# Weight chunks loaded in four spaced transfers, and stores of h issued and awaited piece by piece

## What was changed

Each weight chunk is loaded in four transfers of a quarter of its columns. They wait for the same event as before plus 0, 4, 8 and 12 windows in stage 1, and plus 0, 2, 4 and 6 visits in stage 2. The stores of h get one semaphore for each piece: piece 0 is issued after 11 windows have been placed, piece 1 after 15, the others after 16. Placing a window of the chunk after next waits only for the pieces that the window covers (one for window 0, two from window 1, three from 3, four from 5, five from 7), and the copy of the bounds waits for the last. Bytes and the number of columns in a row of a transfer are as before.

```diff
@@ -61,6 +61,16 @@
 
 
 XORDER, XREADY = tile_order()
+
+
+def placed_by(q):
+    if q == 5:
+        return NW
+    return min(NW, E + (PIECES[q][1] * 128 - 1) // (CAP // 2 + 1))
+
+
+def pieces_under(w):
+    return sum(a * 128 < (w + 1) * CAP for a, _ in PIECES[:5])
 
 
 def tile_parts(i):
@@ -229,7 +239,7 @@
     dma_base = [sem(f"dma_base{i}") for i in range(3)]
     dma_rb = [sem(f"dma_rb{i}") for i in range(8)]
     dma_ring = [sem(f"dma_ring{i}") for i in range(4)]
-    dma_h = [sem("dma_h0"), sem("dma_h1")]
+    dma_h = [[sem(f"dma_h{i}_{q}") for q in range(6)] for i in range(2)]
     dma_hp = [sem("dma_hp0"), sem("dma_hp1")]
     dma_y = sem("dma_y")
     dma_bl = sem("dma_bl")
@@ -300,6 +310,9 @@
         piece_end[n] = m + 1
     NV = len(visits)
 
+    def h_stored(c, q):
+        return dma_h[c % 2][q], 16 * (c // 2 + 1)
+
     with nc.Block() as blk:
         @blk.tensor
         def _(t):
@@ -415,7 +428,7 @@
             def window(c, w, wt):
                 n = c * NW + w
                 if w == 0:
-                    t.wait_ge(dma_ring[c % 4], 16 * (c // 4 + 1))
+                    t.wait_ge(dma_ring[c % 4], 64 * (c // 4 + 1))
                 if c == 0:
                     t.wait_ge(v_xw, (XREADY[w] + 1) // 2)
                     t.wait_ge(a_xw, XREADY[w] // 2)
@@ -453,7 +466,7 @@
                     t.wait_ge(dma_hp[n % 2], 16 * (n // 2 + 1))
                     first = v
                     for k in ks:
-                        t.wait_ge(dma_ring[k % 4], 16 * (8 + k // 4 + 1))
+                        t.wait_ge(dma_ring[k % 4], 64 * (8 + k // 4 + 1))
                 if m >= 4:
                     t.wait_ge(v_y, m - 3)
                 pr = PSB[m % 4]
@@ -747,6 +760,9 @@
 
             def place_h(c, w):
                 n = c * NW + w
+                if c >= 2:
+                    for q in range(pieces_under(w - 1) if w else 0, pieces_under(w)):
+                        v.wait_ge(*h_stored(c - 2, q))
                 v.wait_ge(a_h, n + 1)
                 if n >= 1:
                     v.wait_ge(v_hc, n)
@@ -754,6 +770,8 @@
 
             def copy_bounds(c):
                 v.wait_ge(v_hc, (c + 1) * NW)
+                if c >= 2:
+                    v.wait_ge(*h_stored(c - 2, 5))
                 for b in range(NB):
                     v.tensor_copy(hst[c % 2][:, b * 128:(b + 1) * 128],
                                   hst[c % 2][:, ds(hb[b], 128)]).then_inc(v_bc, 1)
@@ -766,8 +784,6 @@
                     place_h(0, XREADY.index(n - 3))
             copy_bounds(0)
             for c in range(1, NC):
-                if c >= 2:
-                    v.wait_ge(dma_h[c % 2], 96 * (c // 2))
                 for w in range(NW):
                     place_h(c, w)
                 copy_bounds(c)
@@ -778,8 +794,8 @@
             for m, (vi, ks, n) in enumerate(visits):
                 v.wait_ge(pe_y, m + 1)
                 if m in first_visit and vi == 26:
-                    v.wait_ge(dma_h[0], 96 * 16)
-                    v.wait_ge(dma_h[1], 96 * 16)
+                    for q in range(6):
+                        v.wait_ge(*h_stored(NC - 1, q))
                 mk = mask[:, vi:vi + 1]
                 if vi >= NT:
 
@@ -820,13 +836,14 @@
                 return ap.rearrange("p (a n) -> p a n", a=4)
 
             def load_chunk(r):
-                if r >= 4 and r < 36:
-                    g.wait_ge(pe_h, (r - 3) * NW)
-                elif r >= 36:
-                    g.wait_ge(pe_y, last_visit[r - 36])
                 src = d_w1[r] if r < NC else d_w2[r - NC]
-                g.dma_start(row4(ring[:, (r % 4) * 8192:(r % 4 + 1) * 8192]),
-                            row4(src)).then_inc(dma_ring[r % 4], 16)
+                for i in range(4):
+                    if r >= 4 and r < 36:
+                        g.wait_ge(pe_h, min((r - 3) * NW + 4 * i, NC * NW))
+                    elif r >= 36:
+                        g.wait_ge(pe_y, min(last_visit[r - 36] + 2 * i, NV))
+                    g.dma_start(ring[:, (r % 4) * 8192 + i * 2048:(r % 4) * 8192 + (i + 1) * 2048],
+                                src[:, i * 2048:(i + 1) * 2048]).then_inc(dma_ring[r % 4], 16)
 
             g.wait_ge(dma_x[11], 16)
             g.dma_start(row4(wvm), row4(d_wv)).then_inc(dma_wvo, 16)
@@ -894,15 +911,15 @@
                 sy.dma_start(d_base[tt * 128:(tt + 1) * 128, :], x_tile(tt)).then_inc(
                     dma_base[0 if tt < 8 else 1 if tt < 15 else 2], 16)
             for c in range(NC):
-                sy.wait_ge(v_hc, (c + 1) * NW)
                 for q, (a, b) in enumerate(PIECES):
+                    sy.wait_ge(v_hc, c * NW + placed_by(q))
                     if q == 5:
                         sy.wait_ge(v_bc, (c + 1) * NB)
                         h0 = 0
                     else:
                         h0 = HB + a * 128
                     sy.dma_start(d_h[q][:, c, :],
-                                 hst[c % 2][:, h0:h0 + (b - a) * 128]).then_inc(dma_h[c % 2], 16)
+                                 hst[c % 2][:, h0:h0 + (b - a) * 128]).then_inc(dma_h[c % 2][q], 16)
 
             for r, (g, ks) in enumerate(ROUNDS):
                 for i in range(2):
@@ -911,9 +928,10 @@
                         sy.wait_ge(pe_y, piece_end[n - 2])
                     for c in (ks[-1], ks[-1] - 1):
                         if c >= 0:
-                            sy.wait_ge(dma_h[c % 2], 96 * (c // 2 + 1))
+                            sy.wait_ge(*h_stored(c, q))
                     if n == 0:
-                        sy.wait_ge(dma_h[0], 96 * 16)
+                        for k in range(6):
+                            sy.wait_ge(*h_stored(NC - 2, k))
                     nt = PIECES[q][1] - PIECES[q][0]
                     sy.dma_start(hp[n % 2][:, 0:len(ks) * nt * 128].rearrange("p (k n) -> p k n", k=len(ks)),
                                  d_h[q][:, ks[0]:ks[-1] + 1, :]).then_inc(dma_hp[n % 2], 16)
```

## What the kernel has to compute

```python
xn = _layernorm(x)                      # x is (8, 2048, 1024), one batch element on each core
logits = einsum('bth,eh->bte', xn, router_w)
vals, idx = top_k(logits, 2); wts = softmax(vals)
h1 = gelu(einsum('bth,efh->btef', xn, w1) + b1)       # w1 is (8, 4096, 1024)
eo = einsum('btef,ehf->bteh', h1, w2) + b2            # w2 is (8, 1024, 4096)
ffn = sum(take_along_axis(eo, idx) * wts)
out = x + attn(xn) + ffn
```

## Where the time went without the edit

| | |
|---|---|
| time, median of 3 runs | 1703.3 us (1689.52 to 1729.97) |
| profiled execution | 1709.62 us |
| its slowest core's span (core 0) | 1707.8 us |
| spans of cores 0 to 3 | 1707.8, 1673.4, 1680.1, 1695.4 us; granted clock 0.864 to 0.877 |
| spans of cores 4 to 7 | 1682.2, 1673.0, 1700.8, 1680.7 us; granted clock 0.781 to 0.795 |
| core 0, busy | PE 1213.9 us (71%), DVE 863.0 us (51%), ACT 393.7 us (23%) |
| core 0, matmuls of stage 1 (L428) | 4096, busy 488.0 us, idle before 171.1 us |
| core 0, matmuls of stage 2 (L470) | 2496, busy 560.9 us, idle before 60.5 us |
| core 0, landing of one w1 chunk | 19.0 us (median) |
| core 0, landing of one store of h | 17.8 to 18.7 us (median) |

### Profiler output for the unedited kernel

How to read it: one execution, slowest core, us unless ns; L and a number is a source line. 1 busy time by engine, 2 the same in 40 slices (tenths; PEclk the granted TensorE clock), 3 DMA queues, 4 the chain that set the end, 5 groups by cost and what they waited for, 6 DMA issues and landing times.

```text
span 1707.8 us, 25266 instructions; the slowest of 8 cores (1673.0 to 1707.8 us)
## 1 busy us (share of the span) xinstructions
PE 1213.9 (71%) x7754; PEld 756.0 (44%) x7770; DVE 863.0 (51%) x1432; ACT 393.7 (23%) x615; POOL 153.9 (9%) x197
## 2 busy tenths in 40 slices
PE   2739766767677977776777398999999999994000
PEld 1413344666666866665666143444444444440000
DVE  5603221223222222232222597989899999996017
ACT  6400043445444544464444000000000000000000
POOL 1151154000000000000000000000000000000330
PEclk9979876888888988888888799999999999996555
DMA  9908587887887988787887457888888889847999
GB/s 255 198 1 210 151 137 136 148 181 163 175 193 160 186 163 157 156 171 162 174 186 160 109 118 155 189 190 189 185 196 191 191 192 194 193 124 235 318 263 372
DMA packets 74231, 308.57 MB, mean 181 GB/s; under 512 B 10103, under 2 KB 35319, under 8 KB 65664
## 3 DMA queue, kind: packets, MB, share of 16 engines
q0 software_dynamic: 20256, 170.56, 54.6%
q1 hardware_dynamic: 53856, 136.40, 24.6%
HBM read 366.78 MB, written 78.69 MB: 261 GB/s over the span
## 4 chain that ended last, share of the span: by engine, by line
DMA 41%; PE 35%; DVE 8%; SPq 6%; ACT 3%; another core or an unknown queue 3%; issue 3%; DVEq 1%; POOL 0%; ACTq 0%
PE P L470 19%; DMA h<-big 14%; DMA hr<-h 11%; PE P L428 10%; DMA h<-hr 9%; DMA ring<-xn,rows 4%; PE P L369 3%; SPq L904 3%; DMA ring<-base 3%; DVE big L796 2%; SPq L929 2%; DVE big L793 2%; DVE ring L806 1%; DVE ring L804 1%
## 5 line engine op out<-in xcount | busy, mean ns | idle before, releaser
L428 PE MATMUL P<-big,ring 128*128 128x0 bf16 x4096 | 488.0, 285 | 171.1 <-ACT big L535 165.5
L470 PE MATMUL P<-ring,hr 128*128 (+1 forms) x2496 | 560.9, 385 | 60.5 <-DMA hr<-h 26.8
L428 PEld LDWEIGHTS P<-big,ring 128*128 x4096 | 416.2, 102 | 239.2 <-ACT big L535 169.4
L796 DVE SCALAR_TENSOR_TENSOR big<-P,mask,big 128x1024 f32<-128x1024 f32 x333 | 419.9, 1281 | 28.6 <-PE P L470 25.0
L470 PEld LDWEIGHTS P<-ring,hr 128*128 128x128 bf16 x2496 | 245.2, 98 | 375.8 <-issue 98.6
L535 ACT ACTIVATE big<-P,b1w 128x456 bf16<-128x456 f32 x512 | 311.8, 647 | 347.1 <-DVE big L753 144.0
L753 DVE COPY big<-big 128x456 bf16 x256 | 72.1, 282 | 250.3 <-DMA h<-big 151.0
L753 DVE COPY hr<-big 128x456 bf16 x256 | 72.3, 282 | 209.7 <-DMA h<-hr 111.1
L788 DVE SCALAR_TENSOR_TENSOR big<-P,mask,big 128x1024 f32 x77 | 98.8, 1284 | 17.2 <-DVE big L788 12.5
L399 PE MATMUL P<-tris,ring 128*128 128x128 bf16 x456 | 45.9, 269 | 43.8 <-DMA ring<-xn,rows 28.2
L828 POOL DMA_DIRECT2D ring<-w2r x32 | 16.9, 528 | 623.5 <-PE P L470 522.6
(11 more groups left out here) (153 smaller groups left out, 303.2 us busy)
## 6 DMA issues: line engine op xcount, KB each, us to landing
ring<-w1r POOLq DMA_DIRECT2D x32, 2048.0 KB, 19.0
ring<-w2r POOLq DMA_DIRECT2D x32, 2048.0 KB, 16.7
hr<-h SPq DMA_DIRECT2D x30, 672.0 KB, 7.3
hr<-h SPq DMA_DIRECT2D x30, 576.0 KB, 5.4
y<-big SPq DMA_DIRECT2D x32, 512.0 KB, 11.9
h<-hr SPq DMA_DIRECT2D x48, 224.0 KB, 18.7
h<-big SPq DMA_DIRECT2D x48, 224.0 KB, 17.8
h<-hr SPq DMA_DIRECT2D x48, 192.0 KB, 18.6
```

The costliest lines, as they stand in the source:

```text
L428: mm = t.matmul(ps, wt[d], xw[:, w * XW + d * CAP:w * XW + (d + 1) * CAP].shape_from_register(sr[w]), start=(d == 0), stop=(d == ND - 1))
L470: mm = t.matmul(pr[:, j * 512:(j + 1) * 512], hp[n % 2][:, h0:h0 + 128], rhs, start=(ki == 0), stop=(ki == len(ks) - 1))
L796: v.scalar_tensor_tensor(yt, PSB[m % 4], mk, yt, ALU.mult, ALU.add).then_inc(v_y, 1)
```

## A guess before measuring

It took the DMA engines to bound stage 1 at 17.9 us a chunk, saving core 0 65 us (end 1643 us) and core 6 44 us (1700.8 to 1657 us), stage 2 unchanged; it predicted 1652 us, range 1605 to 1698 us.

## On the chip

Run time went down by 2.6%.

The changed kernel takes 1655.22 us (median of 10 runs, 1645.07 to 1692.29) beside 1703.31 us for the kernel before on the same chip. The ratio is 0.9739, with a 95% interval of 0.9695 to 0.9783, so it is 2.6% faster. In two of the ten runs one die was granted a lower clock (about 0.77 and 0.84) and the times were 1688 and 1692 us; ratios here leave such runs out, while the times are medians of all runs. In the profiled execution core 0 is again the slowest, with a span of 1643.3 us; the spans of cores 4 to 7 are 1588.8 to 1621.4 us, at a granted clock of 0.894 to 0.905.

The account below looks back on a forecast made before the run.

Parts of the forecast that it names:

- The long wait of stage 1 goes away: Stage 1, core 0: VectorE waits 19.53 us for stores of h, TensorE idles 13.17 us; most of that wait goes.
- A store no longer shares the DMA engines with a whole chunk issued at the same moment: Stage 1, core 0: second reason given for the shorter wait, with no bytes removed; no size of its own.
- The DMA bound of 17.9 us a chunk: Stage 1, core 0: a DMA share of 0.95 instead of 0.85 bounds a chunk at 17.9 us instead of 20.0.
- The step of 2.1 us a chunk and 65 us in all: Stage 1, core 0: 31 chunks save 2.1 us each, 65 us, so core 0 would end at 1643 us.
- TensorE's own need of 15.3 us a chunk: Stage 1, core 0: 256 matmuls, two chunks, in 30.69 us, so TensorE needs about 15.3 us a chunk.
- Stage 2 itself I take as unchanged: Stage 2: no change expected, as TensorE is 96 to 100% busy there.
- about 7 visits to land: Stage 2: a last quarter of a chunk issued 6 visits late still has about 7 visits to land.
- Core 6 stays at a granted clock of 0.81 and sets the end: Stage 2, core 6: it stays at 0.81, so it, not core 0, sets the end, at 1657 us.
- where 44 were forecast: Stage 1, core 6: if half its chunks still wait, 15 x 2.9 = 44 us saved, from 1700.8 to 1657 us.
- its sum was 1643 us: Core 0: forecast end after saving 65 us in stage 1, with stage 2 unchanged.
- The way to no gain, a TensorE without pauses held at 0.81: Core 0 granted 0.81: stage 2 takes 654 us instead of 565; these 89 us eat the 65, ending near 1710.
- The last step of its forecast: End of the forecast: from core 6's end at 1657 us to the predicted 1652 us.

## Review

### Why the prediction was right in its number, and where its steps failed

The time was forecast at 1652 us (range 1605 to 1698) and measured at 1655.2 us; faster by over 2% had 0.64 and came about. The number owes part of its fit to errors that cancelled. The main cause of the gain: in stage 1 VectorE stood still until all six stores of h had left a buffer, and now it waits for each store just ahead of the windows that need it. With these waits alone changed the kernel took 1651.0 us beside 1693.2 us (ratio 0.9668).

- **The long wait of stage 1 goes away: right.** The prediction said that TensorE idles because VectorE waits for six stores of h to leave a buffer. On core 0 TensorE's longest idle time before a stage 1 matmul that a Gelu ended fell from 19.7 to 3.4 us, and stage 1 with what leads to stage 2 from 750.1 to 656.3 us. Its idle time there was more than halved but not gone (171.1 to 80.2 us). With the stores issued and awaited by piece and the weight loads as before the kernel took 1646.1 us (ratio 0.9691), and with all six stores issued at the end of the chunk and only the waits by piece 1651.0 us (0.9668), so the piecewise wait alone gives the whole net gain, and issuing two pieces early adds nothing measurable.
- **"A store no longer shares the DMA engines with a whole chunk issued at the same moment": right in that the loads matter, wrong on how.** The stores did not land sooner: on core 0 their median from issue to landing went from 18.1 to 23.8 us. With the spaced loads alone, six stores awaited at once as before, the kernel took 1661.4 us (0.9778), and with the same four transfers issued all at once 1654.2 us (0.9763). So the cut into four carries it, which also made the packets of the weights' queue 3.6 KB instead of 14.1 KB; whether the size of the packets or the number of transfers does it stays open. The spacing made no measurable difference to the time. The gains of loads and stores overlap, since both shorten one wait: TensorE's waits for ScalarE on core 0 (350 to 850 us) were 141.9 us before, 79.8 with the loads alone, 77.3 with the stores alone and 73.9 with both.
- **The DMA bound of 17.9 us a chunk: right as a mechanism, mis-sized.** It was worked out at a DMA share of 0.95. The share went to 1.03 and core 0 did 3006 matmuls in 400 to 800 us, 17.0 us a chunk, where the kernel before did 2478 there, 20.7 us. The step of 2.1 us a chunk and 65 us in all measured 3.6 us a chunk in this stretch and 94 us in all. That the DMA engines set this pace was shown by leaving out half of w1's bytes: stage 1 fell by another 91 us (660 to 569 us) and TensorE was 100% busy.
- **TensorE's own need of 15.3 us a chunk: too high.** It was read from 256 matmuls in 30.69 us just behind a pause of 13.17 us, and the first 42 of them (7.2 us) ran at a granted clock of 0.64. Without pauses, in the run with half of w1's bytes, a chunk took 14.0 us at 1.00. The forecast did not suffer, since the DMA bound lay above both.
- **"Stage 2 itself I take as unchanged": wrong, and this is the step that failed in its mechanism.** Core 0's stage 2 went from 599.7 to 627.3 us. The prediction gave a last quarter, issued six visits late, "about 7 visits to land", and did not work out how long that is: at 17.7 us a round of 13 visits they are 9.5 us. In one round of core 0's trace the last quarter took 10.2 us, and the chunk was complete some 21 us after its first issue instead of 16.7, which is more than the round. The cores waited 12 to 24 us each for w2 chunks. With w2 in one transfer and the rest kept none did, and the kernel took 1626.8 us (0.9551 against 0.9739), with stage 2 at 592 us instead of 617; the waits for w2 name some 15 of these 26 us, and the rest goes with the same edit but shows in no wait for a transfer. That edit took away the cut and the spacing together. With four loads issued at once and the stores as before, cores 4 to 7 still waited 8 to 18 us for w2, so the share of each stays open. What the loads give in stage 1 is paid back in stage 2: kept to stage 1 they bring the ratio from 0.9691 (0.961 to 0.9771, the stores alone) to 0.9551 (0.9452 to 0.9651); the intervals touch, but stage 1 moved by 23 us (687 to 664) with stage 2 the same.
- **Core 6 stays at a granted clock of 0.81 and sets the end: wrong.** It was granted 0.90 over the span and ended at 1613.7 us; core 0 set the end, at 1643.3 us. Its stage 1 gave 32 us (697.5 to 665.3) where 44 were forecast, and its stage 2, forecast to stay, gave 60 us (673.8 to 613.6) at a granted clock of 0.97 instead of 0.81 (1200 to 1400 us). The prediction read one execution's clock as a property of those cores. On core 0 its sum was 1643 us, and the measured span 1643.3 is an accident: 94 us gained instead of 65, less 28 us lost in stage 2 instead of none.
- **The way to no gain, a TensorE without pauses held at 0.81: not borne out.** With half of w1's bytes left out, all eight cores were 100% busy at 1.00 for 300 us of stage 1. In the changed kernel's trace the cores were granted 0.88 to 1.00 over stretches of 150 to 200 us between 300 and 1400 us. The prediction's sum for this case is also off: 1707.8 - 65 + 89 is about 1732 us, not 1710. The last step of its forecast, from core 6's end at 1657 us to 1652 us, has no reason given either.

Why stage 2 lost less with the loads alone (604 us in the median) than with the whole change (617), though its code is the same, is open; the half-byte run also shows 600 to 631 us over its cores. The loads alone ran on the same chip as the 592 us with w2 in one transfer, which puts the cost there at 12 us; the 26 us are the whole change's.

### What to carry to other kernels

When a buffer is freed by several transfers, wait for each just ahead of the part that it frees: the total of the waiting fell only from 262 to 228 us in stage 1 here, but the buffers in flight caught the short waits better than the long ones (TensorE's waits for ScalarE 165.5 to 73.9 us). Before splitting and spacing a load, work out how long the last part has to land: in stage 1 a chunk had about three chunk times, in stage 2 one round, and there the split and spaced loads cost 12 to 26 us, beside a gain of 69 us in stage 1. Before adding up the gains of two parts of a change, ask whether they shorten the same wait.

### What the runs showed of the hardware

- One load of 2 MB (bf16) in rows of four blocks moved in packets of 14.1 KB; the same bytes as four transfers of a column block each moved in packets of 3.6 KB. In 500 us of stage 1 the weights took 52.90 MB / (500 us x 0.649) = 0.163 MB for each us of the 16 engines' time in the large packets and 58.06 / (500 x 0.741) = 0.157 MB in the small ones, 4% less.
- The share that the profile gives for the DMA engines went up to 1.04, over one. At 1.03 they set the pace of stage 1 (it fell by 91 us with half of w1's bytes left out). The share alone does not tell: 0.84 went with a TensorE that hardly waited in the half-byte run, and 0.83 with long waits in the kernel before (core 0, 400 to 800 us).
- The granted clock was 0.81 on cores 6 and 7 of the kernel before with TensorE 100% busy, 1.00 on all eight cores of the half-byte run with TensorE 100% busy (400 to 700 us). How busy a core is doesn't tell its clock; what does was not settled.
